# The last feed-forward tile quantized in three chunks of columns, and a looser wait before the down products

**Profile.** One profiled execution on the slowest core, in us unless ns is written; L12 is line 12 of the kernel. 1 busy time (PEld: TensorE's weight loads), 2 busy tenths in 40 slices (PEclk: granted clock), 3 DMA queues, 4 the chain that ended last, 5 costly groups with the idle time before them and its releaser, 6 DMA issues. The chain is left out here.

```text
span 2183.9 us, 43991 instructions
## 1 busy us (share of the span) xinstructions
PE 2125.7 (97%) x17252; PEld 1838.1 (84%) x17252; DVE 1624.2 (74%) x2818; ACT 868.1 (40%) x1805; POOL 96.7 (4%) x162
## 2 busy tenths in 40 slices
PE   6999999999999999999999999979999999999998
PEld 5888898888888888888888888858888888888886
DVE  5767777777677777777777777758787877878765
ACT  5555455455554554555545545432111111111111
POOL 0000000000000000000000000000000000000000
PEclk9999999999999999999999999989999999999999
DMA  4443444534534445344344453432001000010000
GB/s 159 117 128 91 127 103 124 133 95 118 132 90 122 107 123 135 96 116 133 95 123 106 121 137 97 116 118 87 30 30 42 29 29 29 34 38 29 24 20 29
DMA packets 124444, 197.24 MB, mean 90 GB/s; under 512 B 29824, under 2 KB 72320, under 8 KB 121840
## 3 DMA queue, kind: packets, MB, share of 16 engines
q1 hardware_dynamic: 123552, 193.55, 32.9%
q10 hardware_dynamic: 720, 1.31, 0.2%
HBM read 75.67 MB, written 23.33 MB: 45 GB/s over the span
## 5 line engine op out<-in xcount | busy, mean ns | idle before, releaser
L730 DVE TENSOR_REDUCE row_max<-max_bank 128x1 f32<-128x376 f32 (+1 forms) x896 | 450.4, 537 | 163.1 <-PE max_bank L552 162.6
L631 ACT ACTIVATE probs<-score_bank 125x448 f32<-125x448 f32 x768 | 399.9, 542 | 291.1 <-PE score_bank L566 288.2
L526 PE MATMUL proj_bank<-attention_operands 128*128 128x256 f32 x2304 | 304.7, 282 | 0.0
L566 PE MATMUL score_bank<-qstack,kstack 103*128 103x224 f32 x1536 | 300.3, 282 | 1.4 <-DMA kstack<-k_low 1.3
L504 PE MATMUL proj_bank<-attention_operands 128*128 128x376 f32 (+1 forms) x1536 | 291.1, 338 | 7.4 <-DVE k_low L752 3.8
L526 PEld LDWEIGHTS proj_bank<-attention_operands 128*128 128x128 f32 x2304 | 288.9, 189 | 0.1
L566 PEld LDWEIGHTS score_bank<-qstack,kstack 103*128 103x128 f32 x1536 | 256.3, 191 | 37.0 <-issue 35.1
L504 PEld LDWEIGHTS proj_bank<-attention_operands 128*128 128x128 f32 x1536 | 263.5, 191 | 11.0 <-DVE k_low L752 5.4
L1283 ACT ACTIVATE f_act_gate<-gate_bank 128x512 f32<-128x512 f32 (+1 forms) x84 | 47.3, 563 | 504.4 <-PE up_bank L1233 504.4
L1233 PE MATMUL gate_bank<-gate_up,early 128*128 128x512 f32 (+1 forms) x1008 | 233.7, 381 | 1.5 <-PEq L1404 1.5
L1233 PE MATMUL up_bank<-gate_up,early 128*128 128x512 f32 (+1 forms) x1008 | 228.8, 376 | 0.0
(11 more groups left out here) (134 smaller groups left out, 2773.8 us busy)
## 6 DMA issues: line engine op xcount, KB each, us to landing
kstack<-k_low SPq DMA_DIRECT2D x256, 93.8 KB, 2.3
kstack<-early SPq DMA_DIRECT2D x256, 93.8 KB, 2.2
kstack<-k_high SPq DMA_DIRECT2D x256, 93.8 KB, 2.2
ctx_raw<-in_ctx SPq DMA_DIRECT2D x15, 1500.0 KB, 7.7
qstack<-early SPq DMA_DIRECT2D x384, 28.0 KB, 1.9
qstack<-q_part SPq DMA_DIRECT2D x384, 28.0 KB, 1.8
ffn_quant<-fw_share SPq DMA_DIRECT2D x48, 176.0 KB, 2.1
xn<-in_x SPq DMA_DIRECT2D x16, 448.0 KB, 9.7
```

Of the source, the lines that this page charges most:

```text
L526: last = nc.tensor.matmul(out[:, 0:256], ctx_part[cs][:, c, kt * KW:kt * KW + P], w_hi_lo[W_V][ws][:, c, half * 256:(half + 1) * 256], sta ...
L566: last = nc.tensor.matmul(score_bank[j % 2][:, k * SQ:(k + 1) * SQ], kstack[t % 2][0:STK, j, kt * KW:kt * KW + P], qstack[t % 2][:, j, :], ...
L631: nc.scalar.activation(probs[p][:, j, :, :], score_bank[j % 2][0:KW, 0:2 * SQ].rearrange("p (k q) -> p k q", k=2), ACT.Exp, scale=float(DK ...
L730: nc.vector.tensor_reduce(row_max[:, m, kh:kh + 1], mbank[:, 0:KSPLIT[kh + 1] - KSPLIT[kh]], AX.X, ALU.max).then_inc(max_reduced, 1)
```

**Old kernel.**

- median of 3 runs: 2183.93 us (2182.44 to 2186.1)
- the profiled execution, its own time: 2185.45 us
- span of the profiled execution: 2183.9 us
- TensorE (PE) busy: 2125.7 us, 97%
- weight loads (PEld) busy: 1838.1 us, 84%
- VectorE (DVE) busy: 1624.2 us, 74%
- ScalarE (ACT) busy: 868.1 us, 40%
- mean granted TensorE clock: 0.993

**Reference program.**

```python
x = x + cross_attention(layernorm(x), ctx, ...)      # x: (16, 224, 512); this part is not touched
x = x + ffn(layernorm(x))

def fp4_quant_dequant(x):                            # blocks of 16 along the last dim
    scale = jnp.maximum(jnp.max(jnp.abs(xb), axis=-1, keepdims=True) / 6.0, 1e-12)
    return (_GRID[jnp.searchsorted(_MID, jnp.abs(xb / scale))] * jnp.sign(xb) * scale).reshape(shape)

def fp4_linear(x, w):
    return jnp.einsum('bsk,nk->bsn', fp4_quant_dequant(x), fp4_quant_dequant(w))

gate = fp4_linear(x, w_gate)                         # 512 -> 1408
y = fp4_linear(x, w_up)
h = silu(gate) * y
return fp4_linear(h, w_down)                         # 1408 -> 512
```

**Change tried.** Periods 3 to 5 and the last store are replaced by one list of units written out by hand. The quantization of tile 3 alone is done in three chunks of columns, nine steps each, with a semaphore for each chunk; chunk 0 goes to columns F to W of the work buffers, where the input of a later tile stood. A transpose of tile 3 waits for its own chunk. The first down product of every tile waits for the addition two tiles back instead of the addition of the tile before it.

```diff
+def ffn_last_units():
+    def last(c, *steps):
+        return [("last_quant", 3, c, s) for s in steps]
+    def quant(*steps):
+        return [("quant", 3, s, True, False) for s in steps]
+
+    return [("gate_up", 3, 0), *quant(1, 2), ("store", 0), *quant(3, 4), ("load_res", 2), ("turn_h", 1, 0, False),
+            ("hidden", 3, 0), ("gate_up", 3, 1), *quant(5, 6), ("turn_h_lo", 1, 0), ("turn_h", 1, 1, False),
+            ("down", 1, 0), ("turn_h", 1, 2, False), *quant(7), ("hidden", 3, 1), ("turn_h_lo", 1, 1),
+            ("gate_up", 3, 2), *quant(8), ("turn_h_lo", 1, 2), *quant(9), *last(0, 1, 2, 3, 4), ("hidden", 3, 2),
+            ("turn_h", 2, 0, False), ("down", 1, 1), *last(0, 5, 6), ("turn_h_lo", 2, 0), ("turn_h", 2, 1, False),
+            *last(0, 7), ("down", 1, 2), ("turn_h_lo", 2, 1), ("turn_h", 2, 2, False), *last(0, 8, 9), ("turn_h_lo", 2, 2),
+            ("down", 2, 0), ("store", 1), ("load_res", 3), *last(1, 1, 2, 3, 4), ("turn_h", 3, 0, False),
+            ("down", 2, 1), *last(1, 5, 6), ("turn_h_lo", 3, 0), *last(1, 7, 8, 9), ("down", 2, 2),
+            ("turn_h", 3, 1, False), ("down", 3, 0), *last(2, 1, 2, 3), ("turn_h_lo", 3, 1), *last(2, 4, 5, 6),
+            ("store", 2), *last(2, 7, 8, 9), ("down", 3, 1), ("turn_h", 3, 2, False), ("turn_h_lo", 3, 2),
+            ("down", 3, 2), ("store", 3)]
...
-        for n in range(1, 6):
+        for n in range(1, 3):
             body(tiles // 2 - 2, period_units(n, left=4 - n))
-        body(tiles // 2 - 2, [("store", 3)])
+        body(tiles // 2 - 2, ffn_last_units())
...
+    def last_columns(c):
+        return slice(F, W) if c == 0 else chunk(c)
...
                 elif kind == "turn_h":
-                    reached(pe, q_steps, quant_count(tile + 3, QSTEPS))
+                    cols = chunk(c)
+                    if isinstance(tile, int) and tile == tiles - 1:
+                        cols = last_columns(c)
+                        pe.wait_ge(last_steps[c], QSTEPS)
+                    else:
+                        reached(pe, q_steps, quant_count(tile + 3, QSTEPS))
...
                 elif kind == "down":
                     if c == 0:
-                        reached(pe, y_done, tile)
+                        reached(pe, y_done, tile - 1)
...
+                elif kind == "last_quant":
+                    c, step = rest
+                    if step > 1:
+                        dve.wait_ge(last_steps[c], step - 1)
+                    else:
+                        dve.wait_ge(hidden_done, 3 * tile + c + 1)
+                        dve.wait_ge(q_steps, quant_count(tile + 2, QSTEPS))
+                    if step == QSTEPS:
+                        if c == 0:
+                            dve.wait_ge(x_turned, tiles)
+                        else:
+                            dve.wait_ge(h_turned, 3 * tile)
+                    cols = last_columns(c)
+                    blks = slice(cols.start // BLK, cols.stop // BLK)
+                    quantize_step(nc, step, hidden[:, chunk(c)], scaled[:, cols], quantized[:, cols],
+                                  [w[:, cols] for w in work], [s[:, blks] for s in scales]).then_inc(last_steps[c], 1)
```

More of the change, by code:

```diff
@@ L1136, in feed_forward @@
     h_turned = sem("f_h_turned")
+    last_steps = [sem(f"f_last_quant_steps{c}") for c in range(3)]
     h_hi = sem("f_h_hi")
@@ L1245, in body @@
                         col = m * P - CH[c]
+                        at = cols.start + col
                         last = nc.tensor.transpose(turn_bank[1 - c % 2][:, col:col + P],
-                                                   quantized[:, m * P:(m + 1) * P], ident[:, :])
+                                                   quantized[:, at:at + P], ident[:, :])
                     last.then_inc(h_turned, 1)
```

**Forecast.** TensorE bounds the feed-forward part almost throughout; its 31.6 us end stretch, less 22.9 us of work and 1.2 us of remaining gap, ends 7.5 us earlier. Predicted 2176.4 us, range 2173.4 to 2180.4.

**After the run.** About level: a run takes 0.28% less time than it did.

| | before | after |
|---|---|---|
| median, 9 runs each | 2182.44 us (2180.21 to 2186.1) | 2176.71 us (2171.32 to 2182.08) |
| ratio | | 0.9972, 95% interval 0.9960 to 0.9983 |
| span of the profiled execution | 2183.9 us | 2169.7 us |
| mean granted TensorE clock | 0.993 | 0.997 |
| first gate product of the feed-forward part starts | 1473.12 us | 1466.39 us |

The change makes the kernel 0.28% faster, between 3.7 and 8.7 us by the interval. The two profiled spans differ by 14.2 us, but 6.7 of these are there before the feed-forward part begins, in code that the change doesn't touch. From the first gate product of the feed-forward part to the first one of tile 3 both traces take 656.4 us.

The account below looks back on a forecast made before the run.

Parts of the forecast that it names:

- a gain of 7.5 us in the last stretch: End of the feed-forward part: 31.6 us less 22.9 us of TensorE work and 1.2 us of remaining gap.
- The count of TensorE's work: From 2148.93 us to the last addition: 87 down products and 22 transposes, 22.9 us of work in 31.6 us, 8.7 lost.
- the second gap: TensorE gap from 2170.78 to 2172.18 us in the kernel before, said to cost 1.4 us.
- The clock: After the 4.6 us TensorE gap the granted clock reads 0.51; 12 products take 5.49 us instead of 2.8.
- VectorE's schedule: Chunks of tile 3 ready at about 2155.5, 2162, 2168.5 us, TensorE wanting them at 2158, 2163, 2169; no wait arises.
- The gap that stays: At the end, copies of the last transposes still leave TensorE a gap of about 1.2 us.
- what the looser wait is worth: First down products: it removes only a dependence on an addition late in the new order; nothing changes in the steady loop.
- strongest way to no gain: VectorE several microseconds late, a 4.6 us gap stays, clock falls again for 2.7 us: gain 1.4 us, 2182.5 us.

**Why the prediction was right in the time and left open what earned it.**

**Main cause.** The kernel became faster because TensorE no longer stands idle for 4.6 us before the first down product of the second last tile, and so keeps its full clock. Both losses came from VectorE's order: it ran full-width quantization steps of the last tile ahead of a copy of 0.6 us that the product waited for. With VectorE's order changed alone, 4.93 of the 7.40 us were there (the stretch from the last tile's first gate product to the last addition was 46.03 us, against 50.96 before and 43.56 after the change). The rest is what the down products put between the transposes, the chunks and the looser wait bring together.

**The time.** Predicted were 2176.4 us and a gain of 7.5 us in the last stretch. Measured were 2176.71 us and 7.40 us in the traces. The medians differ by 5.7 us; the interval of the ratio allows 3.7 to 8.7. The stretch is the real check of the sum. That the time itself came within 0.3 us is in part luck: the forecast took 7.5 us off 2183.93, a median of three runs, and over nine runs the kernel before took 2182.44.

**The count of TensorE's work.** The forecast took the 87 products and 22 transposes at their price at full clock, 22.9 us, and found 8.7 us lost in 31.6. In the trace after, TensorE works through 20.6 us without a gap at that price (21 products in 4.91 us, 4 transposes in 0.44), with the clock at 1.00. The forecast called the second gap 1.4 us; 0.42 of these are transposes that it counts as work elsewhere, and the idle time is 0.98 us. The 8.7 us don't depend on this, as they were found by difference.

**The clock.** The forecast put 2.7 us down to the clock that falls behind the gap. With 18 extra products in the gap of the old kernel, and nothing else changed, the stretch was 2.70 us shorter and the next 12 products took 3.07 us instead of 5.49. The forecast's way to its 2.7 us was another, 5.49 less 2.8 for the products: that holds 0.27 us which a group behind a gap costs at full clock too, and leaves out 0.28 us of slow transposes, and the two cancel. The granted clock reads 0.51 over the slow products of the old kernel and 1.00 over the others, the levels of 1.2 and 2.4 GHz; TensorE had stood idle for 4.6 of the 5.5 us before them. The Trainium skill ("TensorE: Matmul & The Clock Gate", section "What's actually happening") says that the throttled state is the default and that activity releases it; the run with the extra products agrees: the clock read 1.00 in it where it had read 0.51.

**VectorE's schedule.** The forecast walked through VectorE's list with 0.65 us for a step of 512 columns and had the three chunks ready at 2155.5, 2162 and 2168.5 us. In the trace, moved by the 6.75 us by which this execution reached the last tile earlier, they were ready at 2155.3, 2162.2 and 2168.5; a step took 0.69 us. TensorE came to the tightest of them 0.7 us later. No wait arose, as forecast.

**The gap that stays.** The forecast left 1.2 us for the copies of the last transposes; it measured 1.16. Behind it the last 9 products take 2.38 us instead of 2.10, a slower start of 0.28 us that the sum left out.

**The step that the forecast sized at nothing: what the looser wait is worth.** The forecast said that it "takes away only a dependence on an addition that VectorE does late in this new order", and gave it no price. That nothing changes in the steady loop held: from the first gate product of the feed-forward part to that of the last tile both kernels take 656.4 us. But the new order stands on this wait. With the first down product of every tile in the changed kernel waiting again for the addition of the tile just before it, there were two gaps of 1.8 and 3.3 us, each with products behind it that took 1.8 us longer, at a granted clock of 0.63 and 0.77, and the stretch was 52.25 us, 8.7 more than with the change and 1.3 more than before it. In the old order the looser wait alone changed nothing (50.99 us against 50.96), as that addition ended at 2154.57 and the product it holds back started at 2159.34. The parts of the change can't be added up: the wait is worth 0 alone and 8.7 us beside the new order. The forecast's strongest way to no gain was late VectorE steps; what the runs show to undo the gain, and more, is the new order without this wait.

**What the forecast didn't ask: are the chunks needed?** Hardly. With the last tile quantized in one piece and the down products of the two tiles before it still moved between the transposes, the stretch was 43.96 us and the kernel took 2176.95 us, the same as with the chunks within what the runs can tell; the traces put the chunks at 0.4 us there, and at 1.25 us where the products aren't moved. The quantization in one piece has 10.8 us of VectorE work (the nine steps summed), and the products of the two tiles before it cover all but a wait of 0.4 us. The chunks also cost VectorE time: a step takes 0.69 + 0.69 + 0.56 = 1.94 us in three pieces and 1.62 in one, 0.16 us for each further instruction. The Trainium skill ("Perfetto Trace Analysis", section "Optimizing Scalar/DVE Operations") puts the overhead of a VectorE instruction on the on-chip memory at about 60 ns, twice that in profiled latency, and says that instructions may be broken up where VectorE causes bubbles on another engine. These traces show 0.16 us for each instruction more, somewhat above the doubled figure; and of the 7.40 us, breaking the instructions up accounts for 0.4, putting them in another order for 4.93.

**Open.** The moved products weren't run by themselves, with VectorE's old order. With chunks and an early VectorE order but the products in the old order and the old wait the stretch was 44.78 us, so beside these two the moved products and the looser wait together are worth 1.2 us. The looser wait was run alone only in the kernel before; how the 1.2 us divide stays open.

**What to carry to other kernels.**

Where an in-order engine holds both long steps with slack and a short copy that another engine waits for, put the copy first before cutting the steps into pieces; here one reordered list gave two thirds of the gain, 4.93 of 7.40 us. After reordering, go through every wait of the kernel again with the new times, also those that cost nothing before: a wait for an addition that was covered in the old order cost 8.7 us in the new one. Price a TensorE gap with the slow clock behind it, which here added 1.5 to 2.7 us to gaps of 1.8 to 4.6 us, and with the slower start of the next products, 0.3 us at full clock too.

**What the runs showed that was not expected.**

In the changed kernel with the tight wait put back, a gap of 1.80 us had a slow clock behind it (12 products in 4.58 us, granted clock 0.63 over them), while the gap of 1.16 us in the changed kernel and one of 1.1 us in the kernel with VectorE's order alone changed left it at 1.00. What was expected of the run with the tight wait had the clock stay at 1.00, which makes 3 of the 7 us by which it came out short; most of the others are the second gap, which it didn't count.

Most of the spread between the traces lies ahead of the part that was changed. The first gate product of the feed-forward part started at 1473.12, 1466.39, 1466.14, 1471.55, 1471.33, 1471.82, 1471.24 and 1472.38 us in the eight traces, a range of 7 us with the same code in front of it. What makes that range stays open. The 656.4 us behind it came out alike to 0.04 us. One run of each kernel could not have told them apart, at 5.7 us between the medians; the length of the end stretch could.
